# Two layers of an RWKV-like block on one core: the next tile's mixes moved into the recurrence, W and K paired, the first tile reordered

### What does this kernel compute?

```python
# one layer, on x (2 x 512 x 512), 32 heads of 16 channels; two such layers follow each other
xa  = layer_norm(x, ln1)                    # E = 512 channels
sx  = previous_row(xa) - xa
th  = tanh((xa + sx * maa_x) @ maa_w1)      # "hidden": 5 groups of 32 columns
m_f = th[:, group f] @ maa_w2[f]            # f in W, K, V, R, G: K of the matmul is 32
x_f = xa + sx * (maa_f + m_f)               # the "mixes"
w   = exp(-exp(time_decay + tanh(x_W @ dec1) @ dec2))
k, v, r = x_K @ Wk, x_V @ Wv, x_R @ Wr
g   = silu(x_G @ Wg)
# recurrence per head: out_t = r_t (u k_t v_t + s);  s = k_t v_t + w_t s
y   = group_norm(out) * g @ Wo;  x1 = x + y
xc  = layer_norm(x1, ln2);  sxc = previous_row(xc) - xc
x2  = x1 + sigmoid((xc + sxc*fr) @ Wfr) * (relu((xc + sxc*fk) @ Wfk)**2 @ Wfv)
```

### What does the change do?

- The hidden layer, its tanh, and the mixes of W and K of a tile move from the feed-forward part of two tiles ahead into the recurrence of one tile ahead, where V's mix already was. The first three columns of the K projection move out of the recurrence, behind its sums.
- W and K are issued alternately, from two row groups into the two banks of PM, in two steps, as R and G were. GpSimd adds all five mixes one after the other, behind the pair join.
- V's second half and R's projection come behind Wo. The seven products of decays are worked out in one run ahead of the first norms' rows (`scale_weights`). The pair sums start earlier among Wg, Wfk and Wfr, and the level copies of ScalarE stand on both sides of the gate's Silu.
- In the first tile R is projected in front of V, into another PSUM tile, the following tile's rows are turned into EX, and the layer's start on VectorE comes after the first norm.
- `keep_busy` issues matmuls with a result that nobody reads, in the first and in the last tile, in front of waits.

```diff
+            def mix_w_k(m, step):
+                if step == 0:
+                    pe.wait_ge(s["hid_tanh"], m + 1)
+                    pe.wait_ge(s["hid_g_tanh"], m + 1)
+                else:
+                    pe.wait_ge(s["mix_scaled"], m * 2 * NF + 2)
+                for j in range(2):
+                    for f in (F_W, F_K):
+                        g = 2 * (f ^ step) + j
+                        rows = slice(DM * f, DM * f + DM)
+                        last = nc.tensor.matmul(PM_BANKS[f][:, j * BT:(j + 1) * BT], MAA2[rows, g * P:(g + 1) * P], TH1[rows, :], start=True, stop=True)
...
+            def keep_busy(bank, count):
+                for _ in range(count):
+                    nc.tensor.matmul(bank, IDENT, CONST[:, 0:2 * P], start=True, stop=True)
...
 # TensorE, in the recurrence of tile n
                 turn_k(n, 2)
                 if nxt:
                     pe.wait_ge(s["kv_masked"], n * NTURN + 8)
-                    mix(m, F_V)
+                    hidden(m, ln)
...
                 turn_k(n, 3)
                 if nxt:
-                    decay_hidden(m)
+                    mix_w_k(m, 0)
...
-                    key_columns(m, ln, (0,))
+                    mix_w_k(m, 1)
...
-                    key_columns(m, ln, (1,))
+                    decay_hidden(m)
+                    mix_v(m)
                 apply(n, (14, 15))
-                if nxt:
-                    key_columns(m, ln, (2,))
...
 # TensorE, feed-forward of tile n
-                by_rows(PM, MX[1], W["Wfr"], s["fr_ready"])
-                if nxt:
-                    sum_pairs(m, 3, 4)
+                by_rows(PM, MX[1], W["Wfr"], s["fr_ready"], (0,))
+                if nxt:
+                    sum_pairs(m, 5, 6)
+                by_rows(PM, MX[1], W["Wfr"], s["fr_ready"], (1,))
+                if nxt:
+                    sum_pairs(m, 6, 7)
                     turn_v(m)
                 pe.wait_ge(w_loaded["Wfv"], (l + 1) * 16)
-                if lp is not None:
-                    pe.wait_ge(s["fr_gate"], n + 1)
-                    hidden(p, lp)
-                if nxt:
-                    sum_pairs(m, 4, 5)
-                    if lp is not None:
-                        mix(p, F_W)
-                    sum_pairs(m, 5, 6)
-                    if lp is not None:
-                        mix(p, F_K)
                 wfv_part(n, 0, 0)
...
 # TensorE, ahead of the loop
+            project(0, 0, F_R, "Wr", PO, "r_ready")
             pe.wait_ge(s["k_copied"], 1)
             project(0, 0, F_V, "Wv", PT, "v_ready")
+            pe.wait_ge(s["weighted_a"], 2)
+            pe.wait_ge(s["state_done"], 1)
+            sum_pairs(0, 0, 1)
...
             pe.wait_ge(s["decay_done"], 1)
-            project(0, 0, F_R, "Wr", PM, "r_ready")
...
 # VectorE
-                    if nxt and t in MIX_AFTER_MASK:
-                        scale_mix(m, ln, MIX_AFTER_MASK[t])
+                    if nxt and t == QUADS - 1:
+                        difference_a(m, ln)
+                    if nxt and t in W_K_AFTER_MASK:
+                        scale_w_k(m, ln, W_K_AFTER_MASK[t])
+                if nxt:
+                    scale_v(m, ln)
```

More of the change, by code:

```diff
@@ L183, in heads_of, with channels_in_ex @@
             return t.rearrange("p (g b h) -> p g b h", g=G, b=B)[:, :, b, :]
+        def channels_in_ex(g):
+            return EX[g // 2][:, g % 2 * BT:(g % 2 + 1) * BT]
         def kt_rows(j, c):
@@ L325, in tile @@
                     return
-                for f in (F_V, F_R, F_G):
+                for f in range(NF):
                     add_mix(m, f)
@@ L351, in deviations, with weight_a @@
                 nc.scalar.activation(RSTD[:, lo:hi], MEANVAR[:, lo:hi, 1], ACT.Sqrt, bias=EPS).then_inc(s["std_ready"], 1)
-            def weight_a(m, l):
+            def weight_a(m, l, channels=None):
                 act.wait_ge(s["turned_a"], m + 1)
                 for g in range(G):
-                    last = nc.scalar.activation(XA[:, g, :, 1:T + 1], PM[:, g * BT:(g + 1) * BT].rearrange("p (b t) -> p b t", b=B), ACT.Identity,
+                    src = PM[:, g * BT:(g + 1) * BT] if channels is None else channels(g)
+                    last = nc.scalar.activation(XA[:, g, :, 1:T + 1], src.rearrange("p (b t) -> p b t", b=B), ACT.Identity,
                                                 scale=VEC[:, l, V_LN1W, g:g + 1], bias=VEC[:, l, V_LN1B, g:g + 1])
@@ L485, in tile @@
                 for j in range(1, len(ORDER)):
+                    if nxt and j == 3:
+                        hidden_tanh(m)
                     take_kt(n, j)
@@ L507, in tile @@
                 if nxt:
+                    take_decay(m, ln)
+                deviations(n + 3, 0, 2 * B if lp is not None else B)
+                if nxt:
                     take_v(m)
-                deviations(n + 3, 0, 2 * B if lp is not None else B)
+                weight_c(n, l)
                 if nxt:
@@ L614, in hidden, with mix_v @@
                 last.then_inc(s["hid_ready"], 1)
-            def mix(m, f):
-                w2, th = MAA2[DM * f:DM * f + DM, :], TH1[DM * f:DM * f + DM, :]
+            def mix_v(m):
+                rows = slice(DM * F_V, DM * F_V + DM)
                 for h in range(2):
[L619 to L623, removed]
+                    pe.wait_ge(s["mix_scaled"], m * 2 * NF + 2 * F_K + h + 1)
                     for g in (2 * h, 2 * h + 1):
-                        last = nc.tensor.matmul(PM[:, g * BT:(g + 1) * BT], w2[:, g * P:(g + 1) * P], th, start=True, stop=True)
+                        last = nc.tensor.matmul(PM[:, g * BT:(g + 1) * BT], MAA2[rows, g * P:(g + 1) * P], TH1[rows, :], start=True, stop=True)
                     last.then_inc(s["mix_ready"], 1)
+            def mix_w_k(m, step):
[9 more added lines that the diff above has]
+                        last = nc.tensor.matmul(PM_BANKS[f][:, j * BT:(j + 1) * BT], MAA2[rows, g * P:(g + 1) * P], TH1[rows, :], start=True, stop=True)
+                        if j == 1:
+                            last.then_inc(s["mix_ready"], 1)
             def mix_r_g(m, step):
@@ L726, in turn_k, with key @@
                     transposes(KB[ORDER[j] % 3], h, s["kt_ready"])
-            def key_columns(m, l, groups):
-                pe.wait_ge(s["kt_copied"], m * 2 * len(ORDER))
-                project(m, l, F_K, "Wk", PT, "k_ready", groups)
+            def key(m, l):
+                pe.wait_ge(s["dhid_tanh"], m + 1)
+                project(m, l, F_K, "Wk", PT, "k_ready")
             def turn_first_k(m):
@@ L775, in tile @@
                 nxt = ln is not None
-                if nxt:
-                    pe.wait_ge(s["mix_scaled"], m * 2 * NF + MIX_DONE[F_K])
-                else:
-                    pe.wait_ge(s["ffn_gated"], n * B)
+                pe.wait_ge(s["fr_gate"], n)
                 pe.wait_ge(s["kt_copied"], n * 2 * len(ORDER) + 2)
@@ L837, in tile @@
                     mix_r_g(m, 0)
[L838 to L843, removed]
+                    key(m, ln)
                 pe.wait_ge(s["gnormed"], n + 1)
@@ L848, in tile @@
                 if nxt:
-                    pe.wait_ge(s["decay_done"], m + 1)
-                    project(m, ln, F_R, "Wr", PM, "r_ready", HALVES[0])
+                    decay(m)
+                    pe.wait_ge(s["k_copied"], m + 1)
+                    project(m, ln, F_V, "Wv", PT, "v_ready", HALVES[0])
+                    mix_r_g(m, 1)
                 pe.wait_ge(s["gated"], n + 1)
@@ L909, in _ @@
             pe.wait_ge(s["const_loaded"], 32)
+            keep_busy(PO[:, 0:2 * P], 4)
             turn_a(0)
+            keep_busy(PO[:, 0:2 * P], 6)
             hidden(0, 0)
-            for f in (F_W, F_K, F_V):
-                mix(0, f)
+            mix_w_k(0, 0)
+            mix_w_k(0, 1)
+            mix_v(0)
             decay_hidden(0)
             mix_r_g(0, 0)
+            pe.wait_ge(s["dhid_tanh"], 1)
+            project(0, 0, F_K, "Wk", PT, "k_ready", HALVES[0])
             mix_r_g(0, 1)
-            project(0, 0, F_K, "Wk", PT, "k_ready")
+            project(0, 0, F_K, "Wk", PT, "k_ready", HALVES[1])
             decay(0)
+            pe.wait_ge(s["mix_scaled"], 2 * NF)
+            turn_a(1, channels_in_ex)
+            project(0, 0, F_R, "Wr", PO, "r_ready")
             pe.wait_ge(s["k_copied"], 1)
             project(0, 0, F_V, "Wv", PT, "v_ready")
-            pe.wait_ge(s["decay_done"], 1)
-            project(0, 0, F_R, "Wr", PM, "r_ready")
[L923 to L927, removed]
-            sum_pairs(0, 0, 3)
-            turn_v(0)
-            hidden(1, 0)
-            sum_pairs(0, 3, 5)
-            mix(1, F_W)
+            pe.wait_ge(s["weighted_a"], 2)
+            pe.wait_ge(s["state_done"], 1)
+            sum_pairs(0, 0, 1)
+            pe.wait_ge(s["v_copied"], 1)
+            project(0, 0, F_G, "Wg", PT, "g_ready", (0, 1))
+            sum_pairs(0, 1, 2)
+            project(0, 0, F_G, "Wg", PT, "g_ready", (2,))
```

(46 more changed lines are left out.)

165 lines of the change are left out of this document (74 added, 91 removed).

### What did one profiled run look like?

The page is one execution under the profiler, slowest core; times in us unless marked ns, Lnnn a source line. Parts: engine busy times, 40 slices in busy tenths (PEclk is TensorE's granted clock), DMA queues, the critical chain, the costliest instruction groups (busy, mean ns, idle before and its releaser), DMA issues. The chain is left out here.

```text
span 975.8 us, 15239 instructions
## 1 busy us (share of the span) xinstructions
PE 885.7 (91%) x5920; PEld 611.2 (63%) x5920; DVE 650.4 (67%) x1170; ACT 312.1 (32%) x506; POOL 295.4 (30%) x195
## 2 busy tenths in 40 slices
PE   3985899999999999999999999998999999997768
PEld 2672487746866488655866478654877468753635
DVE  3427954888458874788468974688448894479561
ACT  2043214342244314332145313541144322442122
POOL 0424411442025331353015431254115420353000
PEclk9696599999999899998999999998999899998979
DMA  9300000000000002300001110000000000000000
GB/s 342 145 1 0 1 2 1 1 1 0 0 0 0 0 3 87 130 1 1 1 26 62 44 45 1 1 1 23 0 0 0 0 23 1 1 1 22 2 0 22
DMA packets 5076, 24.13 MB, mean 25 GB/s; under 512 B 608, under 2 KB 1248, under 8 KB 2848
## 3 DMA queue, kind: packets, MB, share of 16 engines
q1 hardware_dynamic: 5024, 23.41, 6.5%
HBM read 21.31 MB, written 2.10 MB: 24 GB/s over the span
## 5 line engine op out<-in xcount | busy, mean ns | idle before, releaser
L306 POOL TENSOR_TENSOR PR<-RB,KB 128x512 f32<-128x512 f32 x80 | 97.5, 1230 | 110.3 <-PE EX L690 62.3
L274 POOL TENSOR_TENSOR MX<-MX,XA 128x1024 f32<-128x1024 f32 x32 | 69.3, 2175 | 203.4 <-DVE MX L1032 168.5
L690 PE MATMUL EX<-PR,CONST 64*64 64x512 f32 (+1 forms) x352 | 62.4, 629 | 15.7 <-issue 9.5
L300 POOL TENSOR_TENSOR PR<-RB,KB 128x512 f32<-128x512 f32 x16 | 37.8, 2379 | 124.8 <-DVE SQ L985 90.8
L1220 DVE TENSOR_TENSOR ST<-EX,CONST 128x512 f32<-128x512 f32 x64 | 41.9, 687 | 49.7 <-PE EX L702 49.4
L625 PE MATMUL PM<-TH,MAA 32*128 32x256 f32 x192 | 58.3, 456 | 10.8 <-DVE MX L1019 9.9
L585 PE MATMUL PO<-Wfv,KT 128*128 128x512 f32 x112 | 64.6, 717 | 0.0
L567 PE MATMUL PT<-MX,Wk 128*128 128x256 f32 x256 | 64.5, 398 | 0.0
L1080 DVE TENSOR_TENSOR QB<-EX,VB 128x512 f32<-128x512 f32 x56 | 38.5, 688 | 38.0 <-PE EX L690 37.9
L576 PE MATMUL PO<-Wo,XM 128*128 128x512 f32 x128 | 58.6, 611 | 2.2 <-DVE XM L1169 1.5
L306 POOL TENSOR_TENSOR XM<-RB,KB 128x512 f32<-128x512 f32 x40 | 47.2, 1189 | 42.6 <-PE EX L690 42.6
(11 more groups left out here) (177 smaller groups left out, 1822.1 us busy)
## 6 DMA issues: line engine op xcount, KB each, us to landing
Wk<-squares SPq DMA_DIRECT2D x2, 1024.0 KB, 7.7
Wv<-squares SPq DMA_DIRECT2D x2, 1024.0 KB, 9.5
Wr<-squares SPq DMA_DIRECT2D x2, 1024.0 KB, 8.1
Wg<-squares SPq DMA_DIRECT2D x2, 1024.0 KB, 9.1
Wo<-squares SPq DMA_DIRECT2D x2, 1024.0 KB, 11.5
Wfk<-squares SPq DMA_DIRECT2D x2, 1024.0 KB, 12.3
Wfr<-squares SPq DMA_DIRECT2D x2, 1024.0 KB, 13.3
Wfv<-squares SPq DMA_DIRECT2D x2, 1024.0 KB, 14.3
```

The lines of the kernel that those rows point to most:

```text
L274: nc.gpsimd.tensor_tensor(mx[:, :, :, :], mx[:, :, :, :], XA[:, :, :, 1:T + 1], ALU.add).then_inc(s["mixed"], 1)
L300: nc.gpsimd.tensor_tensor(o[:, :], RB[0][:, k0:k0 + nb], KB[0][:, k0:k0 + nb], ALU.mult).then_inc(s["product_ready"], 1)
L306: nc.gpsimd.tensor_tensor(o[:, :].rearrange("p (k t s) -> p k t s", t=h, s=h), r.unsqueeze(3).broadcast_to(shape), k.unsqueeze(2).broadcas ...
L690: last = nc.tensor.matmul(EX[h][to:to + 64, j * BT:j * BT + wide], heads, PR[BUFFER[PAIRS[p][h]]][rows, lo_col:lo_col + wide], start=True, ...
```

### How fast was the old version?

| what | value |
|---|---|
| median of 3 runs | 979.99 us (977.44 to 981.22) |
| the profiled execution's own time | 977.61 us |
| its span | 975.8 us |
| TensorE busy | 885.7 us, 91% of the span |
| VectorE busy | 650.4 us, 67% |
| GpSimd busy | 295.4 us, 30% |
| ScalarE busy | 312.1 us, 32% |
| TensorE busy from 145 to 400 us | 246.06 of 255 us, granted clock 0.98 |
| TensorE busy from 400 to 520 us | 114.63 of 120 us, granted clock 0.97 |

### What happened to the run time?

Faster: a run takes 3.9% less time than it did.

The changed kernel takes 939.6 us, the median of four runs (938.4 to 948.5), against 980.1 us before. The ratio is 0.961, with a 95% interval of 0.956 to 0.966: 3.9% faster, where 940 us was forecast. The profiled run has a span of 936.7 us against 975.8, so 39.1 us are to be found.

A forecast was written before the change was run, and what follows sets the result against it. The prediction took TensorE to bound the kernel between first and last tile, and VectorE to set the pace behind the first pair sums. Steady part 19, first tile 18 and last tile 3 make 40 us, so 940 us, between 918 and 964.

The forecast's parts named there:

- With R ahead of V the pair sums can begin some 10 us sooner: First tile: pair sums, begun at 76.23 us before, start some 10 us sooner; part of that tile's 18 us.
- VectorE sets the pace behind them, and some 8 us of moved work leave: First tile, behind the pair sums: the second tile's differences and two mixes leave, some 8 us, returning partly in a later recurrence.
- Between the first and the last tile the kernel is bound by TensorE, so work taken off it comes off the time: Steady part: TensorE is busy 246 of 255 us at clock 0.98, so work removed from it shortens the time.
- 2.2 us of work and 1.55 us of waiting go, less 1 us, so about 2.7 us a tile, 7 tiles: 19 us: Steady part: pairing W and K saves work and a VectorE wait, less about 1 us of new recurrence waits; 19 us.
- The last tile's clock can be lifted by the fillers: 3 us: Last tile: filler matmuls standing in waits lift its clock of 0.74, for 3 us.
- The strongest way to a slower kernel: Recurrence chain over engines: TensorE waits 5 us more per tile, pair sums 3 us more; 996 us; chance of slower 0.07.

### Why was the prediction right, and where it was not?

The forecast was 940 us and the time 939.6, and the forecast gain of 40 us met 39.1 us of span. The terms did not meet theirs so well. In the first tile (all that comes ahead of the first recurrence) 18 us were forecast and 23.9 measured; in the last (from the eighth recurrence on) 3 and 6.0; in the steady part between them 19 and 9.2. The errors cancelled, so that the sum came this close is luck.

**The main cause of the gain is the first tile: its recurrence starts at 96.8 in place of 120.7 us, 23.9 of the 39.1 us.** Single parts were undone one at a time to divide it. With V projected ahead of R again the recurrence starts at 105.0 us, 8.2 later. With the second tile's differences, hidden layer and two mixes added back between the pair sums it starts at 105.6 us, 8.8 later. Without the filler matmuls it starts at 97.8, 1.0 later. That makes 18.0 us. Of the other 5.9, 2.8 were won ahead of the end of K's projection; 3.1 us are not assigned. Not undone by themselves were the second tile's transposes and G's projection, which no longer stand ahead of the pair sums, and five products of decays, 2.8 us of VectorE's time, which left the stretch behind the first pair sum. These parts need not add up: fillers alone in the old kernel won 6.5 us.

**"With R ahead of V the pair sums can begin some 10 us sooner": they began 13.6 us sooner, but mostly for other reasons.** With V put back ahead of R the first pair sum starts at 66.59 us in place of 62.67, so R's place gave 3.9 of the 13.6. Another 2.8 us were won by the end of K's projection, and the remaining 6.9 came with the rest of the new order, which wasn't tried by itself: before, G's projection (7.07 us) and the second tile's transposes, which waited 4.12 us for VectorE, stood between R's projection and the first pair sum. The other 4.3 of the 8.2 us that V ahead of R cost arose behind the first pair sum, where that kernel spent 13.6 us at half clock (a granted clock of 0.50) and the changed kernel none.

**"VectorE sets the pace behind them, and some 8 us of moved work leave": right.** VectorE was busy 19.59 of 20 us there before and 19.50 after, and the work put back cost 8.8 us. The Trainium skill, "TensorE: Matmul & The Clock Gate", section "HAM oscillation — how this bites in real kernels", takes the cost of a slow clock as half of the time spent in it. By that estimate the 13.6 us at half clock behind the pair sums of the kernel without fillers would cost 6.8 us; the stretch from the first pair sum to the first recurrence was 0.4 us longer, 34.5 in place of 34.1, as VectorE filled most of it (in the changed kernel 27.8 us, and 19.50 of the last 20). Where TensorE is the bound, the rule agrees with this trace: 20.5 us at half clock made a tile 9.6 us longer.

**"Between the first and the last tile the kernel is bound by TensorE, so work taken off it comes off the time": this step failed for the place where the work stood.** With nothing but W and K paired in the kernel before, the time rose to 985.5 us against 980.7, ratio 1.005 (1.003 to 1.007), though TensorE's busy time in a tile fell by 3.1 us (some 1.4 by the pairs, the rest because less of it stood at half clock). In the profiled runs 5.2 us of the loss stand in the first tile and 2.9 in the steady part. TensorE's 91% of busy time hid that VectorE ran the stretch of the pair sums: TensorE's wait for VectorE in front of the second mixes grew from 1.55 to 2.54 us, and GpSimd's addition and its next pair product moved beside two VectorE multiplications, which then took 2.10 and 1.55 us where 0.7 is usual. The Trainium skill, "SBUF — State Buffer", section "Who interferes with whom", says that a VectorE instruction with two SBUF inputs contends with a GpSimd instruction that reads SBUF, and calls the ports they share an exclusive lock. This trace agrees: the addition ran from 448.16 to 450.33 us, and the multiplication that began at 448.78 ended at 450.88. Both effects are read from the trace; neither was undone by itself. So pairing did not pay at the old place. At the new one it did: W and K one after the other in the recurrence cost 1.0 us in a middle tile, 1.2 on the mean of seven, of 1.72 us of matmuls saved, most of the rest being a new wait of 0.4 to 0.6 us for VectorE's mask (about 1 us of new waits was forecast).

**"2.2 us of work and 1.55 us of waiting go, less 1 us, so about 2.7 us a tile, 7 tiles: 19 us": the size was right for a middle tile, its parts and the count were not.** The work that went is 1.72 us: K's 2.43 us, taken as full speed, ended at half clock. (The row taken for 8 + 8 instructions in 1.1 us holds 4 + 4 of them; two such steps make 2.2 us either way.) A middle tile took 112.4 us with 6.8 us at half clock before and 106.4 with none after. With half of the slow time taken off, as in all that is said here of full clock, it won 2.6 us. But of the seven periods from one recurrence to the next, the first won only 0.6 us and the last lost 2.0. Before, the tile next to last did nothing for a tile two ahead, as there is none, and its period was 104.3 us at full clock; now it holds the last tile's hidden layer and mixes, and takes 106.3. Work moved out of the first tile came back there. At full clock the steady part won 12.5 us, not 19: 4.3 by the move with W and K still one after the other, 8.2 by the pairs.

**The clock between the first and the last tile was left out of the sum.** The changed kernel's profiled run spent 47.8 us of its steady part at half clock, before it was 41.3, and half of the difference, 3.3 us, is the last piece between 12.5 and the measured 9.2. The clock also goes with the spread of 10 us in this kernel's own runs: the one of 948.5 us had a mean granted clock of 0.953, the other three 0.962 to 0.964. And it is why the whole time stayed the same, or fell, with V put back ahead of R, with the moved work put back, and with W and K one after the other: their steady parts had 23.9 to 30.7 us at half clock.

**"The last tile's clock can be lifted by the fillers: 3 us": right in kind, forecast at half its size.** The clock rose from 0.86 to 0.99 and the tile took 71.8 in place of 77.8 us; without fillers it took 78.1.

**The strongest way to a slower kernel** was a chain over all engines inside the recurrence, with 5 us more of waiting in a tile, and 3 us more where the pair sums lost their filler. The first part did not come, the second nearly did, and other waits went: TensorE idled 4.0 us in a tile after (106.4 - 102.44) and 4.4 before (112.4 - 107.97). Below are TensorE's waits in one tile, before and then after (engine, line, tile <- who was waited for: us, times, longest):

```profile
PE PM L625 <- DVE MX L1019: 1.5, 1, 1.5
PE EX L702 <- DVE ST L1220: 1.4, 1, 1.4
PE EX L595 <- DVE XM L985: 1.1, 1, 1.1
...
```

```profile
PE EX L699 <- issue: 2.6, 1, 2.6
PE EX L711 <- DVE ST L1244: 1.3, 2, 0.9
```

The waits for the mixes' scaling (1.5 us) and for the norm's rows (1.1) are gone. One of 2.6 us in front of the second pair sum, between two pieces of the G projection, is new. The profile names no releaser for it in this tile ("issue"), but in four of the seven periods it names VectorE's first multiplication of pair sums (`OE`), with 2.8 us. In this tile, too, TensorE goes on when that one (L1102) is done. Timeline of the changed kernel:

```profile
378.48 2.71 DVE L1084 TENSOR_TENSOR RB<-RB,WT 128x512 f32<-128x512 f32 x2
...
380.55 3.46 POOL L306 TENSOR_TENSOR PR<-RB,KB 128x512 f32<-128x512 f32 x2 [0.63 <-DVE RB L1084]
381.11 1.76 DVE L1055 TENSOR_TENSOR KB<-KB,WT 128x512 f32<-128x512 f32 x1
...
382.80 1.27 DVE L1102 TENSOR_TENSOR OE<-EX,VB 128x512 f32<-128x512 f32 x2
...
384.17 0.66 PE L699 MATMUL EX<-PR,CONST 64*64 64x256 f32 x8 [2.61 <-issue]
```

Three multiplications of R and K, which take 0.69 us each elsewhere, take 4.5 us here beside GpSimd's pair products, and the pair sums wait behind them. Waits were exchanged, not removed. What a middle tile won, it won in TensorE's work at full clock.

### What carries over to other kernels?

A stage in which the bound engine is 95% busy can still be paced by another: before taking work off it, look whether the other engine has gaps in that stage, and move the second engine's share of the work out first. When work moves between stages of a pipelined loop, count the first and the last pass by themselves, since work that leaves one end comes back at the other. When an undone part costs about what was forecast, look where in the stage the time was lost: it can be another mechanism of the same size. And where the granted clock of TensorE changes between runs, compare stages between landmarks with the time at half clock beside them; a whole time can hide a loss of 8 us.

### What did the runs show of the hardware?

- In the changed kernel TensorE's clock stood at 0.50 from 546.8 to 560.3 us while the engine was busy in all 13.50 us of it. What ran there were state products of 64 and 32 rows or columns, the decay's hidden layer, V's mix with 32 rows and the first matmuls `PO<-CONST,OE`. In the 20.1 us ahead of the fall TensorE was busy 18.70 us, with state products, transposes, the hidden layer and the mixes, and no wait was over 0.8 us. In the periods that begin at 312.1 and at 756.9 us the same instructions ran at 1.00; a whole tile of the same program takes 106.4 or 116.0 us.
- With W and K one after the other, each of the seven periods had the same 3.4 us at half clock and took 109.0 to 109.8 us; the changed kernel had 0, 3.4, 0, 3.4, 20.5, 17.1 and 3.4. What decides between the patterns was not tried.
- VectorE was busy 590.8 us in the steady part after the change and 548.4 before, for 15 instructions more of 974. The 49 multiplications there that scale R went from a mean of 694 to 944 ns, the slowest, 1992 ns, from 789: some now stand beside GpSimd's first pair products, ahead of the new wait of 2.6 to 2.8 us.
